# Rounding the FFN weights tile by tile in the first stage, spilled to DRAM, and an LN2 apply moved behind the last hidden group

## The chip, the cores and the metric

One Trainium2 chip, 8 cores, one program on all of them. The batch of 16 sequences is split, two sequences (8192 tokens) to a core; the cores don't talk to each other. The metric is the device time in microseconds of the slowest core.

## What is computed

Cut to what matters (x is [16, 4096, 1024], float32):

```python
# stage A: a gated state-space layer
u, gate = split(x @ W_in.T)                      # W_in [2048, 1024]
b_t = u @ W_state.T                              # 128 states
dt_t = min(softplus(u @ W_dt.T + b_dt), 10)
decay = clip(exp(-dt_t * rate), 0, 1)
h_t = decay * h_{t-1} + (1 - decay) * b_t        # along the sequence
z = (h @ W_C.T) * silu(gate) + x * D
x = layernorm(x + z @ W_out.T)
# stage B: a feed-forward layer in fixed point
wq = clip(round(w * 64), -128, 127) / 64         # both weights, biases too
xq = clip(round(x * 16), -128, 127) / 16
h = relu(clip(round((xq @ w1q.T + b1q) * 16), -128, 127) / 16)   # 4096 hidden
x = layernorm(x + h @ w2q.T + b2q)
```

## The kernel before

All activations lie transposed, channels on partitions. The program is written out by hand: Python loops append instructions to one list for each engine, in the order of the code, and each waits for counts of semaphores (`tm` counts PE's groups, `vd` DVE's operations, `sd` ACT's, the `q...` are DMAs). An engine works through its list in order. SP and POOL only issue DMAs, and a DMA's waits stand in the queue of the engine that issues it.

Matmuls go in groups (`mm_group`, lines 197 to 211: 8 or 32 matmuls into one PSUM bank). `take_bank` hands out the eight banks in turn, and PE waits until the last reader of that bank has freed it. Nearly all matmuls have line 209 (all but the last of a group) or 206 (the last), and all DMAs line 224, so they are told apart by their tiles.

Stage A, `for it in range(NTA + 1)`, 16 tiles of 512 tokens. PE's order in a tile: 8 groups for u (winT_sb), 1 for bt (wstT_sb), 1 for dt (wdtT_sb), 8 gate groups (winT_sb), 8 groups z_sb x woutT_sb of the tile before, 8 single matmuls y (hb_t x wcT_sb). ACT: copies of u, exp and ln for dt, then dec_t (waits for DVE's ld_t), then eight silus of the gate groups, which free their banks. DVE: ld_t (line 333), omd_t (340), c_t (345, reads bt's bank), the scan (353), hb_t (357), eight r_sb adds (388) of the tile before, eight ztmp (414) and eight z_sb (420). r_sb is stored to the DRAM tensor r1s from ACT's queue; xb is loaded three tiles ahead from POOL's queue, cast from float32 to bf16.

Between the stages the FFN weights are rounded (`stage_quant`, from line 446). They can't be loaded sooner, as w1q and w2q (64 KB of each partition apiece) overlay the weights and tiles of stage A. Sixteen rounds: SP loads 2 MB of float32 into wstage_a or wstage_b, DVE does three operations over 128x4096 (lines 458, 462, 466), the last into w1q or w2q. Two staging buffers; only the wait for the operation two rounds back stands ahead of a load.

Stage B, `for it in range(-1, NTB + 1)`, 32 tiles of 256 tokens in a pipeline of three: LN1 of tile it+1, the second matmul of tile it-1 (8 groups of 32, hq_sb x w2q), the first of tile it (32 groups of 8, xq_sb x w1q). The 32 groups go by fours (`gsub` 0 to 7): DVE reads four banks into htmp8b (706), rounds (713) and clamps into hq_sb (721). LN2 of tile it-1: after the matmuls of `gsub` 6 two tiny groups broadcast mean and inverse deviation over the partitions (row x ones_row, `emit_bcasts`), and DVE applies them (`emit_apply`, lines 552 and 558: eight operations that read the mean's bank, eight that read the other, into ob, which SP stores to outT). LN1 uses the same helper. Counted along the loop, the two banks of the LN2 broadcasts are the ones that the first and the second w2q group of the next iteration take.

Of the kernel before, what the change touches and what calls it, by code (L numbers as in the profile page):

```python
# [7 lines left out]
F32 = mybir.dt.float32  # L8
BF16 = mybir.dt.bfloat16
# [25 lines left out]
def build_nc(debug=False):  # L35
# [10 lines left out]
    vecs = nc.dram_tensor("vecs", [128, 64], F32, kind="ExternalInput").ap()  # L46
    outT = nc.dram_tensor("outT", [D, NTOK], F32, kind="ExternalOutput").ap()
    r1s = nc.dram_tensor("r1s", [D, NTOK], BF16, kind="Internal").ap()

    dbg = {}  # L50
    if debug:
# [21 lines left out]
    def sb(name, shape, dtype, region, at=None):  # L73
        if at is None:
            off = (ptr[region] + 31) // 32 * 32
            ptr[region] = off + nbytes_pp(shape, dtype)
        else:
            off = at
        assert off + nbytes_pp(shape, dtype) <= SB_TOP, (name, off)
        h = nc.alloc_sbuf_tensor_at(name, shape, dtype, offset=off)  # L80
        handles[name] = (h, off)
        return h
# [48 lines left out]
    sqb2 = sb("sqb2", [128, DC, TB], BF16, "B")  # L131

    _wsbase = handles["sp_t"][1]
    wstage = [
        sb("wstage_a", [128, HID], F32, "A", at=_wsbase),
        sb("wstage_b", [128, HID], F32, "A", at=_wsbase + HID * 4),
    ]
    wstage4 = [
        sb("wstage4_a", [128, 4, D], F32, "A", at=_wsbase),
        sb("wstage4_b", [128, 4, D], F32, "A", at=_wsbase + HID * 4),  # L140
    ]
    assert _wsbase + 2 * HID * 4 <= SB_TOP
    assert _wsbase >= handles["w2q"][1] + HC * D * 2, "staging overlaps w2q"
    assert ptr["A"] <= SB_TOP and ptr["B"] <= SB_TOP

    with contextlib.ExitStack() as st:
# [1 line left out]
        pb = [en(nc.psum_tensor(f"pb{i}", [128, 512], F32)) for i in range(8)]  # L148
        sems = {k: en(nc.semaphore(k)) for k in (
            "qw", "qx0", "qx1", "qx2", "qa0", "qa1", "qy0", "qy1", "qo",  # L150
            "qt0", "qt1", "qd", "tm", "sd", "vd")}

        prog = {e: [] for e in ENGS}
        cnt = {k: 0 for k in sems}
# [133 lines left out]
        load_xb(1)  # L288
        load_xb(2)

        for it in range(NTA + 1):
            t = it
            tp = it - 1
# [107 lines left out]
            if t < NTA:  # L401
                if debug and t == 1:
                    wait("V", "qd", dbgA_qs[0])
                y_groups = []
                for e in range(DC):
                    b, tv = mm_group(
                        [(wcT_sb[:, e * 128:(e + 1) * 128], hb_t[:, t % 2, :])],
                        full, pre_waits=[("vd", hb_vv)])
                    y_groups.append((b, tv))
                wait("V", "sd", silu_done[t])  # L410
                for e in range(DC):
                    b, tv = y_groups[e]
                    wait("V", "tm", tv)
                    vv = op("V", lambda E, b=b, e=e, p=t % 2: E.tensor_tensor(
                        out=ztmp8[:, e, :], in0=full(b), in1=sg[:, p, e, :],
                        op=ALU.mult), inc="vd")
                    free_bank(b, "vd", vv)
                wait("V", "vd", vv, selfdep=True)
                for e in range(DC):
                    vv = op("V", lambda E, e=e, p=t % 3: E.scalar_tensor_tensor(  # L420
                        out=z_sb[:, e, :], in0=xb[:, p, e, :],
                        scalar=vecs_sb[:, 2 + e:3 + e], in1=ztmp8[:, e, :],
                        op0=ALU.mult, op1=ALU.add), inc="vd")
                z_done[t] = vv
                if debug and t == 0:
                    dma("Y", "qd", dbg["xb0"].rearrange("(c p) t -> p c t", p=128),
                        xb[:, 0, :, :], pre=[("vd", z_done[0])])
                    dma("Y", "qd", dbg["w0"][:, :], winT_sb[:, 0, :],
                        pre=[("vd", z_done[0])])
                    dma("Y", "qd", dbg["u0"].rearrange("(c p) t -> p c t", p=128),  # L430
                        u_bf[:, 0, :, :], pre=[("sd", u_copy_done)])
                    dma("Y", "qd", dbg["dec0"][:, :], dec_t[:, 0, :],
                        pre=[("vd", scan_vd[0])])
                    dma("Y", "qd", dbg["h0"][:, :], h_t[:, 0, :],
                        pre=[("vd", scan_vd[0])])
                    dma("Y", "qd", dbg["z0"].rearrange("(c p) t -> p c t", p=128),
                        z_sb[:, :, :], pre=[("vd", z_done[0])])
# [6 lines left out]
        wq_loads = []
        first_stage = True

        def stage_quant(dst_ap, src_ap, ncols, si, shape4=False):
            nonlocal first_stage
            pre = list(endA) if first_stage else []
            if len(wq_loads) >= 2:  # L450
                pre.append(("vd", wq_loads[-2][1]))
            first_stage = False
            stg = wstage4[si] if shape4 else wstage[si]
            qv = dma("Y", "qt%d" % si, stg[:, 0:ncols] if not shape4 else stg[:, :, :],
                     src_ap, pre=pre)
            wait("V", "qt%d" % si, qv)
            sap = stg[:, :, :] if shape4 else stg[:, 0:ncols]
            v = op("V", lambda E, s=sap: E.tensor_scalar(
                out=s, in0=s, scalar1=64.0, scalar2=MAGIC,
                op0=ALU.mult, op1=ALU.add), inc="vd")  # L460
            wait("V", "vd", v, selfdep=True)
            v = op("V", lambda E, s=sap: E.tensor_scalar(
                out=s, in0=s, scalar1=MAGIC, scalar2=127.0,
                op0=ALU.subtract, op1=ALU.min), inc="vd")
            wait("V", "vd", v, selfdep=True)
            vv = op("V", lambda E, s=sap, d=dst_ap: E.tensor_scalar(
                out=d, in0=s, scalar1=-128.0, scalar2=1.0 / 1024.0,
                op0=ALU.max, op1=ALU.mult), inc="vd")
            wq_loads.append((qv, vv))

        for k in range(DC):
            stage_quant(w1q[:, k, :],
                        w1T.rearrange("(k p) h -> p k h", p=128)[:, k, :],
                        HID, k % 2)
        for k4 in range(HC // 4):
            stage_quant(w2q[:, 4 * k4:4 * k4 + 4, :],
                        w2T.rearrange("(k p) e -> p k e", p=128)[:, 4 * k4:4 * k4 + 4, :],
                        HID, k4 % 2, shape4=True)
        wq_done = wq_loads[-1][1]

        r1_load = [None] * NTB
        r1ld_free_T = [None] * NTB
# [4 lines left out]
        def load_r1(tb):  # L487
            assert r1_load[tb] is None, tb
            pre = []
            if tb < 3:  # L490
                pre += endA + [("vd", wq_loads[-1][1])]
            if tb >= 2:
                pre += [("tm", r1ld_free_T[tb - 2]), ("vd", r1ld_free_V[tb - 2])]
            src = r1s.rearrange("(c p) t -> p c t", p=128)[:, :, tb * TB:(tb + 1) * TB]
            r1_load[tb] = dma("Y", "qy%d" % (tb % 2), r1ld[:, tb % 2, :, :], src, pre=pre)

        load_r1(0)
        load_r1(1)
        prev_htmp_v = [wq_loads[-1][1]]
        prev_htmp_s = [0]  # L500

        def emit_sq1(n):
# [60 lines left out]
        for it in range(-1, NTB + 1):  # L563
# [4 lines left out]
            if do1:  # L568
                p1 = t1 % 2
                wait("T", "qy%d" % p1, r1_load[t1])  # L570
                wait("T", "vd", wq_done)
                if "sq1_sd" not in state[t1]:
                    emit_sq1(t1)
                src1 = [r1ld[:, p1, c, :] for c in range(DC)]
                dst1 = [x1_sb[:, p1, c, :] for c in range(DC)]
                bm1, tvm1 = mm_group([(ones_bf[:], src1[c]) for c in range(DC)],
                                     lambda b: row_slice(b, TB))
                bv1, tvv1 = mm_group([(ones_bf[:], sqb1[:, c, :]) for c in range(DC)],
                                     lambda b: row_slice(b, TB),
                                     pre_waits=[("sd", state[t1]["sq1_sd"])])  # L580
                r1ld_free_T[t1] = max(tvm1, tvv1)
                rows1_vd, sv1 = rows_and_s(bm1, bv1, tvm1, tvv1, rows1)
# [85 lines left out]
            def emit_ln2_rows():  # L668
                rows2_vd, sv2 = ln2_rows[0]
                return emit_bcasts(rows2, rows2_vd, sv2)  # L670
# [18 lines left out]
            if do2:  # L689
                p2 = t2 % 2  # L690
                hq_vd = None
                for gsub in range(HC // 4):
# [32 lines left out]
                    hq_sd = None  # L725
                    prev_htmp_v[0] = v
                    if gsub == 6 and do3:
                        emit_ln2_apply(emit_ln2_rows())
                state[t2]["hq_vd"] = v
            if 0 <= it + 2 < NTB and "sq1_sd" not in state[it + 2]:  # L730
                emit_sq1(it + 2)

# [85 lines left out]
```

How the kernel before makes its waits and increments, by code:

```python
        def wait(eng, sem, val, force=False, selfdep=False):  # L161
            if val is None or val <= 0:
                return
            if not force and not selfdep and own_sem.get(eng) == sem:
                return
            if not force and waited[eng].get(sem, 0) >= val:
                return
            waited[eng][sem] = max(waited[eng].get(sem, 0), val)
            emit(eng, lambda E, s=sems[sem], v=val: E.wait_ge(s, v))
# [4 lines left out]
        def op(eng, fn, inc=None, inck=1):  # L174
            if inc is None:
                emit(eng, fn)
                return None
            cnt[inc] += inck
            emit(eng, lambda E, f=fn, s=sems[inc], k=inck: f(E).then_inc(s, k))
            return cnt[inc]
```

## Time and profile before

| what | us |
|---|---|
| timed runs, median of 2 (3746.68 to 3749.43) | 3748.05 |
| profiled execution | 3614.97 |
| its span, first to last instruction of the slowest core (3) | 3613.4 |
| spans of the eight cores | 3600.4 to 3613.4 |
| PE / DVE / ACT busy in the span | 2887.8 / 2014.0 / 466.7 |

The page and all answers are of core 3. Times in a timeline are from the start of the span. PE is the matmuls, PEld the weight loads beside them, SPq the DMA issues of SP. The granted TensorE clock of the eight cores is 0.924 to 0.927 in the mean.

### The profile page before, as it was taken

The numbers are of one execution on the slowest core, as the hardware profiler recorded it, in microseconds if no ns is written. First come the engines' busy times: TensorE is split into PE (matmuls) and PEld (weight loads), VectorE is DVE, ScalarE is ACT, GpSimd is POOL, SyncE is SP. The second block draws the span as 40 slices with busy tenths as digits, with TensorE's granted clock in tenths as the row PEclk, the third lists the DMA queues.
The fourth block names the chain that finished last, engine by engine and source line by source line (L and its number), as shares of the span: only waits on it lengthen the run. The fifth ranks groups of instructions, "written<-read, shape, count | busy, mean of one in ns | idle before, by whom it ended". The sixth has DMA issues, their size and how long they took to land.

```text
span 3613.4 us, 55361 instructions; the slowest of 8 cores (3600.4 to 3613.4 us)
## 1 busy us (share of the span) xinstructions
PE 2887.8 (80%) x21120; PEld 2085.5 (58%) x21120; DVE 2014.0 (56%) x5836; ACT 466.7 (13%) x979; POOL 19.0 (1%) x26
## 2 busy tenths in 40 slices
PE   2999999991078888878888888878888788878887
PEld 1444444440056666666666666666666666666666
DVE  0344444335765666665555666665555666665555
ACT  1322222220010010000000010000000010000000
POOL 0000000000000000000000000000000000000000
PEclk9999999996589999999999999999999999999998
DMA  8122222215600000000000000000000000000000
GB/s 114 24 47 47 47 47 42 41 24 171 233 15 19 24 19 19 19 21 28 19 19 19 24 19 19 19 23 26 19 19 19 24 19 19 19 25 23 13 13 24
DMA packets 109811, 128.10 MB, mean 35 GB/s; under 512 B 3936, under 2 KB 102240, under 8 KB 108528
## 3 DMA queue, kind: packets, MB, share of 16 engines
q1 hardware_dynamic: 71936, 83.89, 7.1%
q0 software_dynamic: 20976, 23.89, 5.2%
q10 hardware_dynamic: 16640, 16.78, 1.9%
q8 instruction: 173, 2.83, 0.3%
q14 instruction: 86, 0.70, 0.1%
HBM read 98.07 MB, written 50.33 MB: 41 GB/s over the span
## 4 chain that ended last, share of the span: by engine, by line
PE 55%; DVE 35%; issue 5%; DMA 2%; another core or an unknown queue 2%; DVEq 1%; ACT 0%; ACTq 0%; SPq 0%
PE pb L209 49%; DVE htmp8b L706 8%; PE pb L206 6%; DVE htmp8b L713 5%; DVE hq_sb L721 5%; DVE x_sb L552 2%; DVE x_sb L558 2%; DVE ob L552 2%; DVE ob L558 2%; DVE htmp8b L651 2%; DVE htmp8b L646 2%; DVE xq_sb L657 2%; DMA wstage_a<-w1T 1%; DMA wstage_a<-w2T 1%
## 5 line engine op out<-in xcount | busy, mean ns | idle before, releaser
L209 PE MATMUL pb<-hq_sb,w2q 128*128 128x256 bf16 x7936 | 969.4, 285 | 272.2 <-DVE hq_sb L721 272.2
L209 PE MATMUL pb<-xq_sb,w1q 128*128 128x256 bf16 x7168 | 933.5, 277 | 182.6 <-DVE x_sb L558 54.3
L209 PEld LDWEIGHTS pb<-hq_sb,w2q 128*128 128x128 bf16 x7936 | 806.6, 102 | 415.8 <-issue 290.6
L209 PEld LDWEIGHTS pb<-xq_sb,w1q 128*128 128x128 bf16 x7168 | 693.6, 99 | 335.7 <-issue 247.9
L594 DVE SCALAR_TENSOR_TENSOR r_sb<-pb,b2q,x_sb 128x256 bf16<-128x256 f32 x256 | 123.8, 484 | 864.4 <-PE pb L206 864.4
L209 PE MATMUL pb<-xb,winT_sb 128*128 128x512 bf16 x1792 | 430.0, 380 | 63.6 <-DMA xb<-xT 63.6
L706 DVE TENSOR_SCALAR htmp8b<-pb,b1q 128x256 f32<-128x256 f32 x1024 | 424.6, 475 | 36.6 <-DVE hq_sb L721 32.6
L209 PEld LDWEIGHTS pb<-xb,winT_sb 128*128 128x128 bf16 x1792 | 174.9, 98 | 276.7 <-issue 69.9
L206 PE MATMUL pb<-xq_sb,w1q 128*128 128x256 bf16 x1024 | 283.0, 276 | 0.0
L721 DVE TENSOR_SCALAR hq_sb<-htmp8b 128x256 bf16<-128x256 f32 x1024 | 230.5, 288 | 28.2 <-DVE htmp8b L713 0.9
L713 DVE TENSOR_SCALAR htmp8b<-htmp8b 128x256 f32<-128x256 f32 x1024 | 230.5, 288 | 27.8 <-DVE htmp8b L706 0.5
L601 ACT ACTIVATE sqb<-r_sb 128x256 bf16<-128x256 bf16 x256 | 106.6, 416 | 937.0 <-DVE r_sb L594 937.0
L388 DVE TENSOR_TENSOR r_sb<-pb,xb 128x512 bf16<-128x512 f32 x128 | 88.5, 692 | 243.9 <-PE pb L206 243.9
L209 PE MATMUL pb<-z_sb,woutT_sb 128*128 128x512 bf16 x896 | 216.6, 382 | 9.5 <-DVE z_sb L420 9.5
L531 ACT ACTIVATE row<-row,cb_eps 1x256 f32<-1x256 f32 x64 | 32.5, 507 | 1418.2 <-DVE row L525 1405.2
L209 PEld LDWEIGHTS pb<-z_sb,woutT_sb 128*128 128x128 bf16 x896 | 88.1, 98 | 117.2 <-issue 13.0
L209 PE MATMUL pb<-r1ld,ones_bf 128*1 128x256 bf16 x224 | 31.1, 281 | 154.5 <-DMA r1ld<-r1s 154.5
L333 DVE TENSOR_SCALAR ld_t<-sp_t,negrate 128x512 f32<-128x512 f32 x16 | 7.8, 486 | 208.3 <-ACT sp_t L329 208.3
L312 ACT CAST u_bf<-pb 128x512 bf16<-128x512 f32 x128 | 75.0, 586 | 377.7 <-PE pb L206 377.7
L209 PEld LDWEIGHTS pb<-r1ld,ones_bf 128*1 128x1 bf16 x224 | 16.6, 85 | 166.6 <-issue 161.9
L206 PEld LDWEIGHTS pb<-xq_sb,w1q 128*128 128x128 bf16 x1024 | 101.8, 99 | 13.2
L507 ACT ACTIVATE sqb<-r1ld 128x256 bf16<-128x256 bf16 x256 | 81.4, 399 | 195.1 <-DMA r1ld<-r1s 195.1
(91 smaller groups left out, 1837.2 us busy)
## 6 DMA issues: line engine op xcount, KB each, us to landing
outT<-ob SPq DMA_DIRECT2D x32, 1024.0 KB, 4.5
xb<-xT POOLq DMA_DIRECT2D x16, 1024.0 KB, 14.0
r1s<-r_sb ACTq DMA_DIRECT2D x16, 1024.0 KB, 6.8
r1ld<-r1s SPq DMA_DIRECT2D x32, 512.0 KB, 4.2
wstage_a<-w1T SPq DMA_DIRECT2D x4, 2048.0 KB, 9.8
wstage_b<-w1T SPq DMA_DIRECT2D x4, 2048.0 KB, 10.3
wstage_a<-w2T SPq DMA_DIRECT2D x4, 2048.0 KB, 9.6
wstage_b<-w2T SPq DMA_DIRECT2D x4, 2048.0 KB, 8.5
```

Source lines behind the costliest of these rows:

```text
L206: E.matmul(o, l, r, **kw), inc="tm")
L209: E.matmul(o, l, r, **kw))
L312: sv = op("S", lambda E, b=b, e=e, p=par: E.copy(out=u_bf[:, p, e, :], in_=full(b)), inc="sd")
L388: vv = op("V", lambda E, b=b, e=e, p=parp, xp=tp % 3: E.tensor_tensor(out=r1_sb[:, p, e, :], in0=full(b), in1=xb[:, xp, e, :], op=ALU.add) ...
L507: sqv = op("S", lambda E, c=c, p=p: E.activation(out=sqb1[:, c, :], in_=r1ld[:, p, c, :], func=AF.Square), inc="sd")
L552: E.tensor_tensor(out=d, in0=s, in1=ln_slice(b, TB), op=ALU.subtract), inc="vd")
L558: E.tensor_tensor(out=d, in0=d, in1=ln_slice(b, TB), op=ALU.mult), inc="vd")
L594: r2_vd = op("V", lambda E, b=b, e=e, p=p3: E.scalar_tensor_tensor(out=r2_sb[:, e, :], in0=ln_slice(b, TB), scalar=b2q[:, e:e + 1], in1=x1 ...
L601: sq2_sds.append(op("S", lambda E, e=e: E.activation(out=sqb2[:, e, :], in_=r2_sb[:, e, :], func=AF.Square), inc="sd"))
L706: v = op("V", lambda E, b=b, hc=hc, j=j: E.tensor_scalar(out=htmp8b[:, j, :], in0=ln_slice(b, TB), scalar1=b1q16[:, hc:hc + 1], scalar2=16 ...
L713: v = op("V", lambda E, j=j: E.tensor_scalar(out=htmp8b[:, j, :], in0=htmp8b[:, j, :], scalar1=MAGIC, scalar2=MAGIC, op0=ALU.add, op1=ALU. ...
L721: v = op("V", lambda E, j=j, hc=hc: E.tensor_scalar(out=hq_sb[:, hc, :], in0=htmp8b[:, j, :], scalar1=127.0, scalar2=0.0, op0=ALU.min, op1 ...
```

## The change

It has two parts.

The rounding moves into stage A. 128 rounds on 128x512 tiles stand in for the 16: `emit_wq_stages(8)` comes after each tile's z_sb. The rounded bf16 goes to two new DRAM tensors, and after stage A two transfers bring them back whole: w1q from POOL's queue, w2q from SP's. The staging tiles lie where only stage B's tiles lay.

```diff
+        def emit_wq_stages(n):
+            for _ in range(n):
...
+                pre = []
+                if i >= 2:
+                    pre.append(("vd", wq_state["quant_vd"][i - 2]))
+                qv = dma("Y", "qt%d" % si, wstg[si][:, :], srcap, pre=pre)
+                wait("V", "qt%d" % si, qv)
+                if i >= 2:
+                    wait("V", "qws%d" % si, wq_state["out_q"][i - 2])
+                s = wstg[si][:, :]
...
+                v = op("V", lambda E, s=s, o=woutq[si][:, :]: E.tensor_scalar(
+                    out=o, in0=s, scalar1=-128.0, scalar2=1.0 / 1024.0,
+                    op0=ALU.max, op1=ALU.mult), inc="vd")
+                wq_state["quant_vd"].append(v)
+                oq = dma("Y", "qws%d" % si, dstap, woutq[si][:, :],
+                         pre=[("vd", v)])
+                wq_state["out_q"].append(oq)
...
                 z_done[t] = vv
+                emit_wq_stages(8)
...
+        spill_done = [("qws0", cnt["qws0"]), ("qws1", cnt["qws1"])]
+        w1_rl = dma("G", "qwr", w1q[:, :, :], w1qs[:, :, :],
+                    pre=endA + spill_done)
+        w2_rl = dma("Y", "qw2r", w2q[:, :, :], w2qs[:, :, :],
+                    pre=endA + spill_done)
...
                 wait("T", "qy%d" % p1, r1_load[t1])
-                wait("T", "vd", wq_done)
+                wait("T", "qwr", w1_rl)
+                wait("T", "qw2r", w2_rl)
```

The LN2 apply moves. Its broadcasts stay where they were on PE; its DVE operations go behind `gsub` 7:

```diff
                     if gsub == 6 and do3:
-                        emit_ln2_apply(emit_ln2_rows())
+                        ln2_bcasts = emit_ln2_rows()
                 state[t2]["hq_vd"] = v
+                if do3:
+                    emit_ln2_apply(ln2_bcasts)
```

SP in stage A, the start of its list in the changed kernel (line 225 is the DMA helper there; before, SP has no DMA in stage A):

```order
L225 DMA wstg_a<-w1T 128x512
L225 DMA w1qs<-woutq_a 128x512 [waits vd]
L225 DMA wstg_b<-w1T 128x512
L225 DMA w1qs<-woutq_b 128x512 [waits vd]
L225 DMA wstg_a<-w1T 128x512
```

Loads and spills alternate, each spill with a wait for DVE; a load has none of its own left.

DVE in stage A, first tile, from the scan on: before, and then in the changed kernel (there line 377 is ld_t, 464 is z_sb).

```order
L357 CAST hb_t<-h_t 128x512
L414 TENSOR_TENSOR ztmp_66<-pb,sg 128x512 x8
L420 SCALAR_TENSOR_TENSOR z_sb<-xb,vecs_sb,ztmp_66 128x512 x8
L333 TENSOR_SCALAR ld_t<-sp_t,negrate 128x512
L340 TENSOR_SCALAR omd_t<-dec_t 128x512
```

```order
L401 CAST hb_t<-h_t 128x512
L458 TENSOR_TENSOR ztmp_66<-pb,sg 128x512 x8
L464 SCALAR_TENSOR_TENSOR z_sb<-xb,vecs_sb,ztmp_66 128x512 x8
L319 TENSOR_SCALAR wstg_a<-wstg_a 128x512
L323 TENSOR_SCALAR wstg_a<-wstg_a 128x512
L327 TENSOR_SCALAR woutq_a<-wstg_a 128x512
...
L319 TENSOR_SCALAR wstg_b<-wstg_b 128x512
L323 TENSOR_SCALAR wstg_b<-wstg_b 128x512
L327 TENSOR_SCALAR woutq_b<-wstg_b 128x512
L377 TENSOR_SCALAR ld_t<-sp_t,negrate 128x512
```

Between z_sb and the next tile's ld_t now stand 24 operations, in eight rounds of three, each round behind a wait for its load.

DVE in stage B, the end of the first iteration that has an LN2 apply: before, and then in the changed kernel (723, 730, 738 are there the lines 706, 713, 721 of before, and 568, 574 the apply's 552, 558).

```order
L721 TENSOR_SCALAR hq_sb<-htmp8b 128x256 x4
L552 TENSOR_TENSOR ob<-r_sb,pb 128x256 x8
L558 TENSOR_TENSOR ob<-ob,pb 128x256 x8
L706 TENSOR_SCALAR htmp8b<-pb,b1q_47 128x256 x4
L713 TENSOR_SCALAR htmp8b<-htmp8b 128x256 x4
L721 TENSOR_SCALAR hq_sb<-htmp8b 128x256 x4
L515 TENSOR_SCALAR row_0_53<-pb 1x256
```

```order
L738 TENSOR_SCALAR hq_sb<-htmp8b 128x256 x4
L723 TENSOR_SCALAR htmp8b<-pb,b1q_47 128x256 x4
L730 TENSOR_SCALAR htmp8b<-htmp8b 128x256 x4
L738 TENSOR_SCALAR hq_sb<-htmp8b 128x256 x4
L568 TENSOR_TENSOR ob<-r_sb,pb 128x256 x8
L574 TENSOR_TENSOR ob<-ob,pb 128x256 x8
L531 TENSOR_SCALAR row_0_53<-pb 1x256
```

The sixteen operations of the apply changed places with the last twelve of the hidden layer. PE's own order is the same in both kernels.

## Rows read from the trace of the kernel before

**Rows 1.** The page's head, and busy tenths in 40 slices of 90.3 us.

```profile
span 3613.4 us, 55361 instructions; the slowest of 8 cores (3600.4 to 3613.4 us)
...
PE   2999999991078888878888888878888788878887
...
DVE  0344444335765666665555666665555666665555
...
DMA  8122222215600000000000000000000000000000
```

**Rows 2.** PE's waits: who waited for whom, us in total, times, longest.

```profile
PE pb L209 <- DVE hq_sb L721: 272.2, 32, 10.4
```

**Rows 3.** Timeline, one tile of stage A: start, us, engine, line, operation [idle before].

```profile
453.78 0.48 DVE L333 TENSOR_SCALAR ld_t<-sp_t,negrate 128x512 f32<-128x512 f32 x1 [11.87 <-ACT sp_t L329]
455.09 0.43 DVE L340 TENSOR_SCALAR omd_t<-dec_t 128x512 f32<-128x512 f32 x1 [0.83 <-ACT dec_t L337]
455.63 0.69 DVE L345 TENSOR_TENSOR c_t<-omd_t,pb 128x512 f32<-128x512 f32 x1
...
464.45 1.67 PE L209 MATMUL pb<-z_sb,woutT_sb 128*128 128x512 bf16 x7
...
466.52 0.69 DVE L388 TENSOR_TENSOR r_sb<-pb,xb 128x512 bf16<-128x512 f32 x1 [8.34 <-PE pb L206]
...
478.27 1.89 PE L206 MATMUL pb<-hb_t,wcT_sb 128*128 128x512 bf16 x8
...
479.99 1.67 PE L209 MATMUL pb<-xb,winT_sb 128*128 128x512 bf16 x7
...
484.11 5.39 DVE L420 SCALAR_TENSOR_TENSOR z_sb<-xb,vecs_sb,ztmp 128x512 bf16<-128x512 bf16 x8
```

**Rows 4.** Timeline of DVE and of PE, the last tile of stage A.

```profile
787.27 0.49 DVE L333 TENSOR_SCALAR ld_t<-sp_t,negrate 128x512 f32<-128x512 f32 x1 [11.87 <-ACT sp_t L329]
...
817.60 5.39 DVE L420 SCALAR_TENSOR_TENSOR z_sb<-xb,vecs_sb,ztmp 128x512 bf16<-128x512 bf16 x8
...
839.68 0.69 DVE L388 TENSOR_TENSOR r_sb<-pb,xb 128x512 bf16<-128x512 f32 x1 [1.03 <-PE pb L206]
...
823.14 3.15 PE L209 MATMUL pb<-z_sb,woutT_sb 128*128 128x512 bf16 x7 [9.49 <-DVE z_sb L420]
...
829.05 1.67 PE L209 MATMUL pb<-z_sb,woutT_sb 128*128 128x512 bf16 x7
```

**Rows 5.** Timeline of SP, DVE and PE in the gap between the stages.

```profile
846.64 0.39 SPq L224 DMA_DIRECT2D wstage_a<-w1T  x1
847.08 0.42 SPq L224 DMA_DIRECT2D wstage_b<-w1T  x1
864.00 0.33 SPq L224 DMA_DIRECT2D wstage_a<-w1T  x1
...
861.62 2.29 DVE L466 TENSOR_SCALAR w1q<-wstage_a 128x4096 bf16<-128x4096 f32 x1
...
994.06 1.65 PE L209 MATMUL pb<-r1ld,ones_bf 128*1 128x256 bf16 x7 [154.49 <-DMA r1ld<-r1s]
```

**Rows 6.** The page's DMA issues: count, KB each, median us from issue to landing.

```profile
r1s<-r_sb ACTq DMA_DIRECT2D x16, 1024.0 KB, 6.8
r1ld<-r1s SPq DMA_DIRECT2D x32, 512.0 KB, 4.2
wstage_a<-w1T SPq DMA_DIRECT2D x4, 2048.0 KB, 9.8
```

**Rows 7.** Windows of the gap: busy by engine, then PEclk, DMA share, GB/s.

```profile
846.00:857.00 11.00, 0.00 (x0) 0.00 (x0) 0.18 (x1) 0.00 (x0) 0.00 (x0) 0.50 0.81 267
...
871.00:874.00 3.00, 0.00 (x0) 0.00 (x0) 0.11 (x1) 0.00 (x0) 0.00 (x0) 0.50 0.90 300
...
846.00:989.00 143.00, 0.00 (x0) 0.00 (x0) 109.35 (x48) 0.00 (x0) 0.00 (x0) 0.50 0.68 235
```

**Rows 8.** Timeline of DVE and PE in stage B, where PE waits for hq_sb.

```profile
1060.95 4.86 PE L209 MATMUL pb<-hq_sb,w2q 128*128 128x256 bf16 x31 [4.50 <-DVE hq_sb L721]
...
2025.01 2.73 DVE L552 TENSOR_TENSOR ob<-r_sb,pb 128x256 f32<-128x256 bf16 x8
...
2030.50 1.65 DVE L706 TENSOR_SCALAR htmp8b<-pb,b1q 128x256 f32<-128x256 f32 x4
...
2034.31 6.25 PE L209 MATMUL pb<-hq_sb,w2q 128*128 128x256 bf16 x31 [8.58 <-DVE hq_sb L721]
...
2040.51 3.55 PE L209 MATMUL pb<-hq_sb,w2q 128*128 128x256 bf16 x31
```

More of the change, by code:

```diff
@@ L48, in build_nc @@
     r1s = nc.dram_tensor("r1s", [D, NTOK], BF16, kind="Internal").ap()
+    w1qs = nc.dram_tensor("w1qs", [128, DC, HID], BF16, kind="Internal").ap()
+    w2qs = nc.dram_tensor("w2qs", [128, HC, D], BF16, kind="Internal").ap()
     dbg = {}
@@ L133, in build_nc @@
     _wsbase = handles["sp_t"][1]
-    wstage = [
-        sb("wstage_a", [128, HID], F32, "A", at=_wsbase),
-        sb("wstage_b", [128, HID], F32, "A", at=_wsbase + HID * 4),
-    ]
-    wstage4 = [
-        sb("wstage4_a", [128, 4, D], F32, "A", at=_wsbase),
-        sb("wstage4_b", [128, 4, D], F32, "A", at=_wsbase + HID * 4),
-    ]
-    assert _wsbase + 2 * HID * 4 <= SB_TOP
-    assert _wsbase >= handles["w2q"][1] + HC * D * 2, "staging overlaps w2q"
+    wstg = [
+        sb("wstg_a", [128, 512], F32, "A", at=handles["sqb1"][1]),
+        sb("wstg_b", [128, 512], F32, "A", at=handles["sqb2"][1]),
+    ]
+    woutq = [
+        sb("woutq_a", [128, 512], BF16, "A", at=handles["htmp8b"][1]),
+        sb("woutq_b", [128, 512], BF16, "A", at=handles["htmp8b"][1] + 2048),
+    ]
     assert ptr["A"] <= SB_TOP and ptr["B"] <= SB_TOP
@@ L150, in build_nc @@
             "qw", "qx0", "qx1", "qx2", "qa0", "qa1", "qy0", "qy1", "qo",
-            "qt0", "qt1", "qd", "tm", "sd", "vd")}
+            "qt0", "qt1", "qws0", "qws1", "qwr", "qw2r", "qd",
+            "tm", "sd", "vd")}
         prog = {e: [] for e in ENGS}
@@ L289, in build_nc @@
         load_xb(2)
+        w1r = w1T.rearrange("(k p) h -> p k h", p=128)
+        w2r = w2T.rearrange("(k p) e -> p k e", p=128)
+        wq_stages = []
+        for k in range(DC):
+            for c0 in range(0, HID, 512):
+                wq_stages.append((w1r[:, k, c0:c0 + 512], w1qs[:, k, c0:c0 + 512]))
+        for k in range(HC):
+            for c0 in range(0, D, 512):
+                wq_stages.append((w2r[:, k, c0:c0 + 512], w2qs[:, k, c0:c0 + 512]))
+        wq_state = {"i": 0, "quant_vd": [], "out_q": []}
+        def emit_wq_stages(n):
+            for _ in range(n):
+                i = wq_state["i"]
+                if i >= len(wq_stages):
+                    return
+                wq_state["i"] += 1
+                si = i % 2
+                srcap, dstap = wq_stages[i]
+                pre = []
[6 more added lines that the diff above has]
+                s = wstg[si][:, :]
+                v = op("V", lambda E, s=s: E.tensor_scalar(
+                    out=s, in0=s, scalar1=64.0, scalar2=MAGIC,
+                    op0=ALU.mult, op1=ALU.add), inc="vd")
+                wait("V", "vd", v, selfdep=True)
+                v = op("V", lambda E, s=s: E.tensor_scalar(
+                    out=s, in0=s, scalar1=MAGIC, scalar2=127.0,
+                    op0=ALU.subtract, op1=ALU.min), inc="vd")
+                wait("V", "vd", v, selfdep=True)
+                v = op("V", lambda E, s=s, o=woutq[si][:, :]: E.tensor_scalar(
[5 more added lines that the diff above has]
+                wq_state["out_q"].append(oq)
         for it in range(NTA + 1):
@@ L438, in build_nc @@
                     dbgA_qs[0] = cnt["qd"]
+        emit_wq_stages(len(wq_stages))
         endA = [("tm", cnt["tm"]), ("vd", cnt["vd"]), ("sd", cnt["sd"]),
                 ("qa0", cnt["qa0"]), ("qa1", cnt["qa1"])]
[L444 to L479, printed above, removed]
+        spill_done = [("qws0", cnt["qws0"]), ("qws1", cnt["qws1"])]
[3 more added lines that the diff above has]
+                    pre=endA + spill_done)
         r1_load = [None] * NTB
@@ L490, in load_r1 @@
             if tb < 3:
-                pre += endA + [("vd", wq_loads[-1][1])]
+                pre += endA
             if tb >= 2:
@@ L498, in build_nc @@
         load_r1(1)
-        prev_htmp_v = [wq_loads[-1][1]]
+        wait("V", "qws0", cnt["qws0"])
+        wait("V", "qws1", cnt["qws1"])
+        prev_htmp_v = [cnt["vd"]]
         prev_htmp_s = [0]
```

## Prediction

> **What bounds the kernel now.** I read the busy slices first, then the waits of PE, then the timeline at four places. The slices show three parts [rows 1]. Up to about 840 us (stage A, 16 tiles of 512 tokens) PE is at 9 tenths and DVE at 3 to 4. From there to about 990 us PE stands still and DVE and the DMAs work: that is the rounding of the FFN weights. After it comes stage B, 32 tiles of 256 tokens, PE at 8 tenths and DVE at 5 to 6. PE's waits name one repeated stall in stage B: 272.2 us in 32 times before the first w2q matmul, ended by DVE's last hq_sb write [rows 2].
>
> In stage A the tile is PE's own. A tile's u matmuls start at 479.99; z_sb of the tile before is ready at 484.11 + 5.39 = 489.50, so 9.5 us into the tile [rows 3]. DVE then idles 11.87 us before ld_t and 8.3 us before the r_sb adds. From the ld_t of one tile (453.78) to the last ld_t of the stage (787.27, seven tiles on) it is 7 x 47.6 us, so a tile takes 47.6 us [rows 3, 4]. DVE has room there by busy time, but its room lies between waits that PE and ACT depend on.
>
> **The change part by part: rounding in stage A.** The 16 rounds on 128x4096 become 128 rounds on 128x512, eight after each tile's z_sb and before the next tile's ld_t. On SP each round is a load and then a spill, and the spill waits for the third rounding of the same round. The load of round i+1 is issued behind it. So although there are two buffers, a load never overlaps the rounding ahead of it: DVE waits for the whole flight of seven of the eight loads (the first is issued at the end of the tile before). The price P of one such round:
> - rounding done to SP's next issue: 0.1 (864.00 after 861.62 + 2.29), the spill's issue ahead of the load's: 0.44 (846.64 to 847.08) [rows 5];
> - flight L of a 256 KB load, which the trace doesn't show. Nearest rows: r1ld 512 KB 4.2 us, wstage 2048 KB 9.8 us [rows 6]. A straight line through these two gives 3.3. If time went by bytes alone it would be 9.8 / 8 = 1.2; above stands the 4.2 itself. I take 3.1, near the line and a little under it, since r1ld moves rows of 512 B and the new loads rows of 2 KB;
> - landing to DVE 0.1; three operations as large as L340's 0.43 [rows 3] with 0.1 between them: 1.5.
>
> P = 0.1 + 0.44 + 3.1 + 0.1 + 1.5 = 5.2 us. A batch of eight holds DVE 1.5 + 7 x 5.2 = 38 us instead of the 11.87 that were free.
>
> The Trainium skill (DMA: Bandwidth & Descriptors, Anatomy of one DMA) gives a fixed cost of about 2.0 us for a DMA plus its bytes at 436 GB/s, so 2.6 us for 256 KB. By that estimate P would be 4.7 and the sum below 56 us smaller. No row of this trace shows so small a load alone.
>
> What waits for DVE then: ACT stands at dec_t and every silu is behind it; PE's banks go round by eight, and the seventh gate group needs the bank of bt, which c_t frees. So PE does u, bt, dt and six gate groups and stops. The tile becomes: z_sb ready 9.5, batch 1.5 + 7P + 0.1, ld_t to the end of c_t 2.54 (453.78 to 455.63 + 0.69), handoff 0.1, two gate groups after a long idle, at the half clock: 5.9, as the two groups from 823.14 to 829.05 [rows 4], eight woutT groups 13.8 (464.45 to 478.27), eight y groups 1.7 (to 479.99) [rows 3]. That is 35.2 + 7P = 71.7 us instead of 47.6: +24.1 a tile, 15 times = +362. After the last tile nothing covers the batch: before, z_sb ends at 823.0 and the last r_sb add at 840.4, 17.4 us; now 38 + 8 adds x 0.79 = 44.3, so +27 [rows 4]. Stage A: +389 us. The bytes themselves (33.5 MB in, 16.8 MB out over 1200 us) are hidden; what costs is that the wait for them stands in DVE's queue.
>
> **The gap between the stages.** Before: from SP's first issue at 846.64 to PE's first matmul at 994.06, 147.4 us [rows 5]. All 16 rounds go. In their place 16.8 MB of bf16 come in by two transfers (POOL's queue and SP's), and PE waits for both. The loads of before reached 267 GB/s at a share of 0.81 and 300 at 0.90, and 235 over the gap [rows 7]: 56 to 71 us. I take 60, since two large transfers keep the engines fuller than the ping-pong did, and 3 for the r1ld behind them. 147 - 63 = -84 us. The Trainium skill (DMA: Bandwidth & Descriptors, Specifications) puts a core's share of HBM at some 358 GB/s: 47 us, 13 less; no window of this trace reaches that rate.
>
> **The moved apply in stage B.** Before, DVE ends the seventh group of hq_sb at 2025.0, does the two passes of the LN2 apply (8 x each, 5.5 us), and then the eighth group, 2030.50 to 2034.2; PE, idle since 2025.7, starts at 2034.31 after 8.58 us [rows 8]. Now the eighth group comes first; its matmuls end before PE falls idle at 2025.7, and DVE's first four operations on it take them in the order in which they end, so DVE hardly waits. But PE can't start when hq_sb is ready: the first w2q group takes the bank of the mean broadcast, which only the first pass of the apply frees. So PE waits for eighth group and first pass, and only the second pass (2.7 us) goes beside the first w2q group. That group takes at least the 3.55 us of 31 matmuls at full clock [rows 8], so the second group, which needs the other broadcast's bank, finds it free. The row operations of LN1 behind it are due four groups later, and outT's store goes out 4 us later with tens of us to spare. Gain 2.7 x 31 = -84 us; the most it could be is both passes, 5.5 x 31 = 170, if the bank weren't shared.
>
> Clock: in the gap, with PE idle, the granted clock is 0.50, the lower of its two levels [rows 7]. After 8.58 us idle the first 31 matmuls take 6.25 us, against 3.55 for the next 31; after the one idle of 4.50 us they take 4.86 [rows 8]. The new idle is 5.8 us, so the clock still falls, for a somewhat shorter slow start: I take 0.5 us x 31 = -15, with ends 0 and 84 (no slow start at all: 6.25 - 3.55 = 2.7 us each).
>
> **Sum.** +389 - 84 - 84 - 15 = +206 us on the profiled 3615: 3821. The median of the timed runs of before is 3748, 133 us above the profiled execution. Nothing in the page says where these come from, so I add the same 206 us there: 3954 us, +5.5%. In terms of P the net is 112 P - 380: it is zero at P = 3.4, and reaches 75 us (2%, about what a measurement of this kernel tells from no change) at P = 4.1.
>
> **Rivals.**
> 1. *Loads are short, so the time doesn't grow.* The place is the seven waits per tile for a 256 KB load. For it: DVE is only 3 to 4 tenths busy, and by bytes alone L is 1.2. Against: r1ld of only twice the bytes takes 4.2, and a load of four times r1ld's bytes takes 9.8, far less than four times as long [rows 6]. With L = 1.2, P is 3.3 and the net -7: 3741 us. It decides at L = 1.3; below 1.9 it is within 2%. 8%.
> 2. *The two buffers overlap after all*, so that DVE hardly waits (P near 1.6, batch 13 us). Then tiles stay at 47.6 and the gap's and stage B's gains stand alone: about -182, 3566 us. Against: SP's order has the spill, with its wait, ahead of the next load. 3%.
> 3. *Loads are slow.* xb's 2 MB cast load and the r1s store fly at the same time as the first rounds; r1s takes 6.8 us for its 1024 KB [rows 6]. With L = 4.2, P is 6.3, net +326: 4074 us. 15%.
> 4. *PE no longer drops its clock in stage B.* A further 84 - 15 = 69 us less: 3885 us. For it: the shorter idle; against: the 4.50 us idle was followed by slow matmuls too [rows 8]. 9%.
>
> **How the numbers follow.** The forecast has 65%. Its own spread is L from 2.3 to 3.8 (-90 to +78), reload 56 to 71 (-4 to +11), clock (-69 to +15). The range 3830 to 4065 leaves out rivals 1 and 2 and the far end of 3. Slower by over 2%: the forecast, 3 and 4, 89%; within 2%: the most of rival 1 and a mix of low ends, 7%; faster: rival 2 and a little of 1, 4%.
>
> **What would show it.** In the profile after: SP issues load and spill in turn about 5 us apart in bursts of eight; DVE waits some 3 us for each wstg; PE idles some 20 us before the seventh gate group of each tile, ended by c_t; tiles of about 72 us; a gap of about 63 us; stage B's stall near 5.9 us, ended by ob's first pass rather than hq_sb. It would be wrong if loads of 256 KB land in under 2 us, if a load goes out before the rounding ahead of it is done, or if PE passes the gate groups without c_t.

## The result and the profile after

| | before | changed |
|---|---|---|
| median of the timed runs, us | 3627.38 (10 runs) | 3827.88 (11 runs) |
| profiled execution, span | 3613.4 | 3821.9 |
| ratio of the times | | 1.0574, 95% interval 1.0552 to 1.0596 |

The change makes the kernel 5.7% slower; the forecast was 5.5%. In some executions the cores of one die or of both are granted a lower clock and take some per cent longer, as in both timed runs that stood ahead of the prediction (3748 us), and the ratios leave these out. Most executions of the kernel before take about 3615 us, as the profiled one did. So the forecast is best held against the result by its difference: +206 us were forecast, +208.5 is the difference of the two spans.

The page of the changed kernel, core 3 as before [rows 1]; the slices are 95.5 us now:

```profile
span 3821.9 us, 56533 instructions; the slowest of 8 cores (3807.0 to 3821.9 us)
...
PE   3766766766763388888888888888888888888888
...
DVE  0433433433433366566655666566655666566664
PEclk9888887888886599999999999999999999999999
DMA  7232432333322500000010001000010000000000
```

Stage A now reaches to about 1236 us, with PE at 6 to 7 tenths where it had 9, and DVE still at 3 to 4 tenths: neither is the bound. The stretch without PE has shrunk from some 150 us to under 60.

PE's waits [rows 2], us in total, times, longest:

```profile
PE pb L210 <- DVE c_t L389: 327.9, 15, 24.8
PE pb L210 <- DVE ob L568: 172.6, 29, 6.3
PE pb L210 <- DMA r1ld<-r1s: 88.6, 1, 88.6
...
PE pb L210 <- DVE hq_sb L738: 14.3, 3, 5.1
```

The 272.2 us for hq_sb are gone; 172.6 in 29 waits for the first pass of the apply (ob, line 568) stand in their place, and a new wait for c_t, 21.9 us in the mean in each of 15 tiles, outweighs what was won.

The new wait in the timeline: PE, then DVE, then SP, in one tile of stage A [rows 3].

```profile
708.80 1.67 PE L210 MATMUL pb<-xb,winT_sb 128*128 128x512 bf16 x7
...
732.16 3.15 PE L210 MATMUL pb<-xb,winT_sb 128*128 128x512 bf16 x7 [21.46 <-DVE c_t L389]
...
738.28 1.67 PE L210 MATMUL pb<-z_sb,woutT_sb 128*128 128x512 bf16 x7
```

```profile
713.46 0.43 DVE L319 TENSOR_SCALAR wstg_a<-wstg_a 128x512 f32<-128x512 f32 x1 [3.35 <-DMA wstg_a<-w2T]
...
714.52 0.43 DVE L327 TENSOR_SCALAR woutq_a<-wstg_a 128x512 bf16<-128x512 f32 x1
718.08 0.43 DVE L319 TENSOR_SCALAR wstg_b<-wstg_b 128x512 f32<-128x512 f32 x1 [3.13 <-DMA wstg_b<-w2T]
...
729.48 0.48 DVE L377 TENSOR_SCALAR ld_t<-sp_t,negrate 128x512 f32<-128x512 f32 x1
...
731.32 0.69 DVE L389 TENSOR_TENSOR c_t<-omd_t,pb 128x512 f32<-128x512 f32 x1
```

```profile
710.55 0.43 SPq L225 DMA_DIRECT2D wstg_a<-w2T  x1
715.02 0.32 SPq L225 DMA_DIRECT2D w2qs<-woutq_a  x1
715.39 0.42 SPq L225 DMA_DIRECT2D wstg_b<-w2T  x1
```

Read them together. The sixth gate group ends at 710.7 and PE stands still until 732.16. DVE has the load of 710.55 in hand at 713.46, rounds it until 714.95, and only then (715.02) does SP spill it and issue the next load, which DVE takes up at 718.08. DVE's wait ahead of most rounds is 3 to 4 us, and ld_t (729.48) comes after the last round, not after ACT's sp_t. The two gate groups that then run take 6.1 us at the lower clock (732.16 to 738.28), as forecast (5.9).

DMA issues [rows 6], and DVE's waits for them:

```profile
r1ld<-r1s SPq DMA_DIRECT2D x32, 512.0 KB, 4.9
wstg_a<-w1T SPq DMA_DIRECT2D x32, 256.0 KB, 2.9
...
w1qs<-woutq_a SPq DMA_DIRECT2D x32, 128.0 KB, 1.7
...
w2q<-w2qs SPq DMA_DIRECT2D x1, 51.3
w1q<-w1qs POOLq DMA_DIRECT2D x1, 53.6
```

```profile
DVE wstg_b L319 <- DMA wstg_b<-w1T: 131.2, 32, 7.3
DVE wstg_b L319 <- DMA wstg_b<-w2T: 123.2, 32, 7.0
DVE wstg_a L319 <- DMA wstg_a<-w1T: 86.1, 24, 4.7
DVE wstg_a L319 <- DMA wstg_a<-w2T: 85.0, 24, 4.6
```

The flight of 256 KB, which no row of before showed, is 2.9 us (2.8 to 3.1 in the four groups of loads). The waits are 425.5 us in 112, so 3.8 each, in seven of eight rounds as forecast (16 of the 64 wstg_a rounds, the first of each tile, don't wait).

The gap between the stages and a stall of stage B [rows 5, 7, 8]: SP, PE, and the window of the reload (busy by engine, PEclk, DMA share, GB/s).

```profile
1235.90 0.32 SPq L225 DMA_DIRECT2D w2q<-w2qs  x1
...
1292.35 1.65 PE L210 MATMUL pb<-r1ld,ones_bf 128*1 128x256 bf16 x7 [88.59 <-DMA r1ld<-r1s]
...
1828.73 5.75 PE L210 MATMUL pb<-hq_sb,w2q 128*128 128x256 bf16 x31 [5.93 <-DVE ob L568]
```

```profile
1236.00:1290.00 54.00, 0.00 (x0) 0.00 (x0) 0.00 (x0) 0.00 (x0) 0.55 (x1) 0.50 0.96 317
```

These rows split the difference of the spans without a rest:

| part | before | after | difference | forecast |
|---|---|---|---|---|
| start to the gap | 846.64 | 1235.90 | +389.3 | +389 |
| gap, to PE's first matmul | 147.4 | 56.5 | -91.0 | -84 |
| stage B, to the end | 2619.3 | 2529.5 | -89.8 | -99 |
| sum | | | +208.5 | +206 |

### The profile page after: what moved, and what is told of

Its sections match the earlier page's. It is cut to its first block, busy times and chain, and to the rows that moved or that the text cites. A ratio compares the mean times of both kernels' runs of the same rounds, so it can differ in the third digit from the quotient of the medians.

```text
span 3821.9 us, 56533 instructions; the slowest of 8 cores (3807.0 to 3821.9 us)
## 1 busy us (share of the span) xinstructions
PE 2930.8 (77%) x21120; PEld 2106.8 (55%) x21120; DVE 2067.5 (54%) x6172; ACT 463.9 (12%) x979; POOL 19.5 (1%) x27
## 4 chain that ended last, share of the span: by engine, by line
PE 51%; DVE 30%; DMA 9%; issue 4%; another core or an unknown queue 3%; SPq 1%; DVEq 1%; ACT 0%; ACTq 0%
PE pb L210 45%; PE pb L207 6%; DVE htmp8b L723 4%; DMA wstg_b<-w1T 3%; DMA wstg_b<-w2T 3%; DVE htmp8b L730 3%; DVE hq_sb L738 3%; DVE x_sb L574 2%; DVE x_sb L568 2%; DVE z_sb L464 2%; DVE ob L568 2%; DMA wstg_a<-w1T 2%; DMA wstg_a<-w2T 2%; DVE ztmp L458 2%
## 5 line engine op out<-in xcount | busy, mean ns | idle before, releaser
L210 PE MATMUL pb<-hq_sb,w2q 128*128 128x256 bf16 x7936 | 963.0, 284 | 187.0 <-DVE ob L568 172.6
L210 PE MATMUL pb<-xq_sb,w1q 128*128 128x256 bf16 x7168 | 955.1, 281 | 172.7 <-DVE x_sb L574 54.4
L210 PEld LDWEIGHTS pb<-xq_sb,w1q 128*128 128x128 bf16 x7168 | 708.3, 101 | 324.5 <-issue 225.5
L210 PE MATMUL pb<-xb,winT_sb 128*128 128x512 bf16 x1792 | 460.8, 400 | 393.1 <-DVE c_t L389 327.9
L207 PE MATMUL pb<-xq_sb,w1q 128*128 128x256 bf16 x1024 | 287.8, 281 | 0.0
L319 DVE TENSOR_SCALAR wstg_b<-wstg_b 128x512 f32<-128x512 f32 x64 | 27.3, 427 | 254.4 <-DMA wstg_b<-w1T 131.2
L319 DVE TENSOR_SCALAR wstg_a<-wstg_a 128x512 f32<-128x512 f32 x64 | 27.2, 425 | 171.1 <-DMA wstg_a<-w1T 86.1
L207 PEld LDWEIGHTS pb<-xq_sb,w1q 128*128 128x128 bf16 x1024 | 103.4, 101 | 14.6
L207 PE MATMUL pb<-xb,winT_sb 128*128 128x512 bf16 x256 | 100.5, 393 | 0.0
## 6 DMA issues: line engine op xcount, KB each, us to landing
xb<-xT POOLq DMA_DIRECT2D x16, 1024.0 KB, 16.1
```

Source lines behind the costliest of these rows:

```text
L207: E.matmul(o, l, r, **kw), inc="tm")
L210: E.matmul(o, l, r, **kw))
```

## The experiments

Seven kernels ran, and one of them twice. Ratios are to the kernel before.

**1. The apply alone.** The kernel before with one edit:

```diff
                     if gsub == 6 and do3:
-                        emit_ln2_apply(emit_ln2_rows())
+                        ln2_bcasts = emit_ln2_rows()
                 state[t2]["hq_vd"] = v
+                if do3:
+                    emit_ln2_apply(ln2_bcasts)
```

> The kernel before with only the apply moved behind the eighth group. My theory: the second pass of the apply leaves PE's path, 2.7 us in each of 31 iterations, and the slow start is a little shorter, 84 to 90 us in all: about 3525 us where before has some 3615 (ratio 0.975). PE's stall ahead of the w2q matmuls is 5.9 us, ended by ob's first pass. Rival: stage B became shorter for another reason that came with the other part (other timing of the reloaded weights, the emptier DVE queue); then this kernel stays within 10 us of before.

Measured: 3525.24 us, ratio 0.9763 (0.9746 to 0.978). PE's waits in this kernel:

```profile
PE pb L209 <- DVE ob L552: 173.0, 29, 6.3
```

The 272.2 us became 173.0, ended by the first pass. Stage B, from PE's first matmul to the end, takes 2530.7 us, 88.7 less than before, where both changes together gave 89.8: the whole of stage B's gain belongs to the moved apply. By itself this half of the change is worth 2.4%.

**2 and 3. The rounding alone.** The changed kernel with the opposite edit, the apply back behind `gsub` 6.

> The changed kernel with the apply back between the seventh and the eighth group. My theory: the two parts add up, stage A +389 us, the gap -91 us, nothing in stage B: 3915 us, ratio to before 1.082. Rival: the parts help or hurt each other (the moved apply shifts the clock or the stores): away from 3915 by more than 15 us.

Measured: 3962.34 us, without a ratio to before. It ran once more:

> The same kernel as e2_rounds_only, a second time, since the first was disturbed in every run. Theory: both parts add up, 3915 us, ratio 1.082, PE's wait for c_t 328 us in 15, its wait for hq_sb 272 us in 32. Rival as before: away from 3915 by more than 15 us.

Measured the second time: 3925.61 us, ratio 1.085 (1.0831 to 1.0869). Expected were 3915 and 1.082. In the trace PE waits 330.8 us for c_t in 15 times, as expected, and 237.6 us for hq_sb in 32, where 272 were expected; its w2q matmuls took 298 ns in the mean there instead of 285, which probably accounts for the shorter wait. The two parts add up within some 10 us; what these 10 us are isn't known.

**4. Loads issued one round ahead.** The same bytes, operations and places; only SP's order changes, so that spill i is followed by the load of round i+2 into the buffer just rounded.

```diff
-                pre = []
-                if i >= 2:
-                    pre.append(("vd", wq_state["quant_vd"][i - 2]))
-                qv = dma("Y", "qt%d" % si, wstg[si][:, :], srcap, pre=pre)
-                wait("V", "qt%d" % si, qv)
+                while wq_state["loads"].__len__() < min(i + 2, len(wq_stages)):
+                    wq_load()
+                wait("V", "qt%d" % si, wq_state["loads"][i])
...
                 wq_state["out_q"].append(oq)
+                if i + 2 < len(wq_stages):
+                    wq_load()
```

> The changed kernel, but SP issues the load of round i+2 right behind the spill of round i, so that one load is always in flight while DVE rounds. Same bytes, same DVE work, same place. My theory: the wait for a load in DVE's queue is the whole cost; a buffer's cycle is 1.5 us of rounding + 3.5 us of issue and flight for two rounds, so a batch takes about 18 us instead of 38, c_t comes 2 us after PE runs out of gate groups, and a tile takes about 50 us instead of 72: 3475 us in all. Rival: the bytes or DVE's 24 operations cost the time (the loads take longer when they overlap, or DVE is the bound); then tiles stay above 60 us and the whole above 3650.

Measured: ratio 0.9892 (0.9812 to 0.9971), and 3524.91 us in the execution that was profiled, the fastest of four, where the changed kernel has 3823. SP's first issue of the gap comes at 938.38, 297.5 us sooner than in the changed kernel. So some 300 us of the +389 were the order of two instructions on SP. DVE in one batch, and PE's wait:

```profile
703.21 0.43 DVE L325 TENSOR_SCALAR wstg_a<-wstg_a 128x512 f32<-128x512 f32 x1 [2.21 <-DMA wstg_a<-w2T]
...
704.93 0.43 DVE L325 TENSOR_SCALAR wstg_b<-wstg_b 128x512 f32<-128x512 f32 x1 [0.22 <-DMA wstg_b<-w2T]
...
717.72 0.48 DVE L385 TENSOR_SCALAR ld_t<-sp_t,negrate 128x512 f32<-128x512 f32 x1
```

```profile
PE pb L210 <- DVE c_t L397: 52.8, 15, 5.0
```

The loads fly over each other now, and of two waits one is nearly gone. The rival (bytes or DVE's operations are the cost) is out for these 300 us. But the whole came 50 us later than I expected: I had reckoned a wait of 2 us and no slow start behind it. The wait is 3.5 us in the mean, and even that is followed in 13 of 15 tiles by a gate group that runs slow in part or whole (up to 3.15 us for 7 matmuls instead of 1.67), so a tile takes 53 us, not 50.

**5. Two more banks.** One line in the changed kernel, ahead of the w2q groups:

```diff
                 r2_vds = []
                 sq2_sds = []
+                bank_rr[0] += 2
```

> The changed kernel, with the bank counter moved on by two ahead of the w2q groups, so that the first one doesn't take the bank of the LN2 mean broadcast. My theory: PE's stall of 5.9 us is ended by the bank, so it falls to 3.1 us, ended by hq_sb: 2.8 x 31 = 87 us less, 3738 us; if an idle of 3.1 us no longer lowers the clock, up to 65 us more, 3673. Rival: the bank is a coincidence, PE needs something else at that time (LN1's rows, the store): 3825, no change.

Measured: ratio 1.0354 (1.0307 to 1.0401), from two executions of 3730.82 and 3746.62 us, 3739 in the mean, as the theory had it without a faster clock. On core 1 stage B takes 2442.1 us, 86.8 less than on the same core of the changed kernel. PE's waits and a stall on core 1:

```profile
PE pb L210 <- DVE c_t L389: 326.0, 15, 24.2
PE pb L210 <- DVE hq_sb L739: 100.4, 30, 4.6
...
PE pb L210 <- DVE ob L568: 14.5, 2, 7.8
```

```profile
1876.30 4.87 PE L210 MATMUL pb<-hq_sb,w2q 128*128 128x256 bf16 x31 [3.28 <-DVE hq_sb L739]
```

The wait for ob fell from 172.6 to 14.5 and is now for hq_sb, 3.3 us each. So it was the bank of the mean broadcast that kept half of the moved work on PE's path. The full clock didn't come back: after 3.28 us idle the next 31 matmuls still take 4.87 us here, and up to 6.46 in other iterations, where 3.55 is full speed.

**6. Half as many rounds, twice as wide.** Same bytes and elements; 512 KB a load.

```diff
-            for c0 in range(0, HID, 512):
+            for c0 in range(0, HID, 1024):
...
-                emit_wq_stages(8)
+                emit_wq_stages(4)
```

> The changed kernel with 64 rounds of 1024 columns, four a tile, instead of 128 of 512. Same bytes, same elements on DVE, half as many waits. My theory: the flight of a load is mostly a fixed time (r1ld's 512 KB took 4.2 us, 256 KB took 2.9), so a round costs some 6.3 us instead of 5.1, a batch 21 us instead of 38, PE's wait for c_t falls from 21.9 to about 5 us, a tile from 71 to 54 us: 3550 us in all. Rival: the flight goes by bytes (5.8 us for 512 KB): then the batch is about 29 us, a tile 62 us and the whole above 3650.

Measured: ratio 0.9929 (0.9896 to 0.9962), and 3580 to 3589 us in eight of ten executions, some 33 above the expectation. DMA issues of the page, and PE's wait on core 1:

```profile
wstg_a<-w1T SPq DMA_DIRECT2D x16, 512.0 KB, 4.2
...
wstg_a<-w2T SPq DMA_DIRECT2D x16, 512.0 KB, 3.6
```

```profile
PE pb L210 <- DVE c_t L389: 106.5, 15, 10.3
```

Twice the bytes take 3.6 to 4.3 us in the four groups of loads instead of 2.8 to 3.1, so more than half of a flight is a fixed time, and halving the number of waits takes away two thirds of PE's wait. That wait is 7.1 us, not 5: on core 1 DVE waits 233.3 us in 48 rounds, 4.9 each, and three operations of 0.69 us follow, so a round takes 7.1 us where the expectation had 6.3. The 2.1 us more in 15 tiles are the most of the 33 us.

**7. No loads.** After the first two rounds DVE rounds what lies in the two staging tiles; the spills and the reload stay. The weights of the feed-forward layer are therefore not the true ones.

```diff
-                qv = dma("Y", "qt%d" % si, wstg[si][:, :], srcap, pre=pre)
+                if i < 2:
+                    qv = dma("Y", "qt%d" % si, wstg[si][:, :], srcap, pre=pre)
+                else:
+                    qv = cnt["qt%d" % si]
...
-                    out=s, in0=s, scalar1=64.0, scalar2=MAGIC,
+                    out=s, in0=s, scalar1=f, scalar2=MAGIC,
```

> The changed kernel without the loads of w1T and w2T after the first two rounds: DVE rounds what lies in the two staging tiles again (its first factor then 1 instead of 64), and the spills and the reload stay. Leaves out the true weights of the second layer, so it shows the time alone. My theory: DVE's 24 operations a tile take 12.8 us, 1 us more than the idle time that was free there, so PE never waits for c_t and a tile is at 47.6 us again; stage A's +389 us fall to under +10: 3440 us. Rival: DVE's work, the spills or their bytes carry a part of the cost; then a tile stays clearly above 48 us, and the whole above 3500.

Measured: 3442.91 us, ratio 0.9517 (0.9497 to 0.9538), where 3440 were expected. PE waits for c_t only 2.2 us in all. SP's first issue of the gap:

```profile
851.80 0.32 SPq L225 DMA_DIRECT2D w2q<-w2qs  x1
```

That is 5 us after before's 846.64, with all 384 operations and all spills in stage A. DVE's work and the bytes that go out are hidden; of the +389 us, some 384 come with the loads. This kernel also leaves out the bytes that come in, so that the wait and not the bytes is the cost is shown by experiments 4 and 8, which keep them.

**8. All together.** From the changed kernel: loads ahead (4), two banks (5), four rounds behind hb_t and four behind z_sb, and the reload in halves with PE's waits put where the weights are first read.

```diff
+                emit_wq_stages(4)
                 gate_groups = []
...
-                emit_wq_stages(8)
+                emit_wq_stages(4)
...
+        for q, eng, dst, src, a, b in (
+                ("qwr", "G", w1q, w1qs, 0, DC // 2), ("qwr2", "Y", w1q, w1qs, DC // 2, DC),
+                ("qw2r", "G", w2q, w2qs, 0, HC // 2), ("qw2r2", "Y", w2q, w2qs, HC // 2, HC)):
+            reload[q] = dma(eng, q, dst[:, a:b, :], src[:, a:b, :],
+                            pre=endA + spill_done)
```

> All that the runs point to in one kernel: loads issued ahead as in e3, four rounds after hb_t and four after z_sb in place of eight after z_sb, the two banks of e4, and the reload in halves on both queues, w1q first, with PE waiting for w1q ahead of the first w1q group and for w2q ahead of the first w2q group only. Theory: tiles at 47.6 us (four rounds take some 8.5 us, the two idle stretches of DVE are 11.9 and 8.3 us), so stage A costs nothing; the gap falls to about 31 us (-116), stage B -187 as in e4: 3315 us, ratio 0.917. Rival: the loads ahead of hb_t's rounds or their spills meet PE's or ACT's chain and tiles stay above 49 us, or w2q isn't back in time for the second iteration: above 3350.

Measured: 3323.29 us, ratio 0.9184 (0.9169 to 0.9198), 8.2% faster than before and 13% faster than the changed kernel; 3315 us were expected. Its head and slices, and DVE around ld_t in stage A:

```profile
span 3321.1 us, 56563 instructions; the slowest of 8 cores (3308.5 to 3321.1 us)
...
PE   1999999998488888888888888988888888889887
```

```profile
509.07 0.49 DVE L385 TENSOR_SCALAR ld_t<-sp_t,negrate 128x512 f32<-128x512 f32 x1 [3.52 <-ACT sp_t L381]
...
556.67 0.49 DVE L385 TENSOR_SCALAR ld_t<-sp_t,negrate 128x512 f32<-128x512 f32 x1 [2.87 <-ACT sp_t L381]
```

ld_t waits for ACT again, with 3 us to spare, and a tile takes 47.6 us as in the kernel before. SP's first issue of the gap comes at 854.77, 8 us later than in the kernel before, with all loads, spills and rounding in stage A. The reload is only partly hidden. PE waits 13.7 us for the first r1ld and 22.4 us for the second, whose 512 KB were issued at 855.2, just ahead of the reload, and landed at 892.0, some 37 us later. The third, issued at 875.49, took 40.6 us, the longest of the 32:

```profile
861.04 1.65 PE L210 MATMUL pb<-r1ld,ones_bf 128*1 128x256 bf16 x7 [13.72 <-DMA r1ld<-r1s]
...
892.10 1.65 PE L210 MATMUL pb<-r1ld,ones_bf 128*1 128x256 bf16 x7 [22.37 <-DMA r1ld<-r1s]
```

## Why the prediction was right

By its own steps:

- **A load never overlaps the rounding ahead of it.** Right, and shown: with only SP's order changed, some 300 us went away (4), without loads 384 (7), and with loads ahead and the rounds split between two places all but 8 (8).
- **The price of a round**, P = 5.2. SP's spills from 704.84 to 729.64 are 4.96 us apart in one tile, and over all tiles it is 3.8 of waiting + 1.5 of rounding = 5.3. L was taken as 3.1 and is 2.9. The line through r1ld and wstage gave 3.3: loads of other sizes were a good guide here, since more than half of the flight is a fixed time (6). The estimate from the Trainium skill (DMA: Bandwidth & Descriptors, Anatomy of one DMA) was 2.6; the measured 2.9 lies between it and the value taken. The Trainium skill gives that fit for DMAs that GpSimd issues, which the prediction didn't say; these loads are issued by SP.
- **PE stops ahead of the seventh gate group and waits for c_t**, +24.1 a tile. Right: 21.9 us of wait in 15 tiles, and the start at the lower clock.
- **The tail of stage A**, +27. Stage A as a whole came out at +389.3 against +389. Such closeness is luck: up to the end of the last z_sb (822.99 before, 1187.92 now) it is +364.9 where +362 was forecast, and behind it +24.3 where +27 was, and the two misses cancel. In the tail the eight r_sb adds take 4.87 us, as they stand back to back, where 8 x 0.79 = 6.3 was reckoned:

```profile
1182.53 5.39 DVE L464 SCALAR_TENSOR_TENSOR z_sb<-xb,vecs_sb,ztmp 128x512 bf16<-128x512 bf16 x8
...
1225.93 4.87 DVE L432 TENSOR_TENSOR r_sb<-pb,xb 128x512 bf16<-128x512 f32 x8
```

- **The gap**, -84, measured -91.0. The reload was mis-sized by some 7 us: it ran at 317 GB/s, above the best window of before (300), where 60 us for 16.8 MB are 280. The 358 GB/s of the Trainium skill (DMA: Bandwidth & Descriptors, Specifications) weren't reached over the transfer.
- **The apply**, -84. Right in size and in mechanism: stalls of 5.93 us ended by ob's first pass, the waits ahead of the w2q groups 85.2 us shorter in all (272.2 to 187.0), and the bank is the cause (5).
- **The clock term**, -15. This one failed, in size where it was looked for and in sign over the stage. The first 31 matmuls take 5.6 us in the mean after 5.9 us idle. The 6.25 of rows 8 was one iteration; in before they take 4.8 to 6.4, 5.8 in the mean, so the slow start is nearly the same, and the upper end of the term, 2.7 us each, was too high too. The busy time of the w2q matmuls fell only from 969.4 to 963.0 us:

```profile
L210 PE MATMUL pb<-hq_sb,w2q 128*128 128x256 bf16 x7936 | 963.0, 284 | 187.0 <-DVE ob L568 172.6 <-DVE hq_sb L738 14.3
```

  Over all of stage B PE's busy time, the number behind the length of these windows, didn't fall but rose by 8.4 us (before, then changed):

```profile
994.10:3613.40 2619.30, 2134.68 (x17664) 1748.29 (x17664) 1598.87 (x5312) 245.30 (x641) 0.00 (x0) 0.93 0.06 20
...
1292.40:3821.90 2529.50, 2143.06 (x17664) 1763.01 (x17663) 1601.61 (x5312) 245.70 (x640) 0.00 (x0) 0.93 0.07 21
```

  What rose are the w1q matmuls, from 277 to 281 ns each. Behind three short waits of 1.4 to 1.8 us for LN1 the granted clock now falls a second time in most iterations. Away from the stall ahead of the w2q groups it fell 15 times in the 32 iterations of before, and falls 30 times now (13 to 16 and 30 to 32 on the eight cores; 27 to 31 with the apply alone). The same point of an iteration, before and changed (PEclk is the third number from the end):

```profile
2080.30:2083.70 3.40, 3.40 (x33) 3.05 (x32) 3.03 (x12) 3.13 (x10) 0.00 (x0) 1.00 0.00 0
...
1874.30:1877.60 3.30, 3.30 (x17) 2.35 (x16) 2.94 (x11) 3.05 (x10) 0.00 (x0) 0.50 0.00 0
```

  A slower PE waits less for DVE in turn (for htmp8b 26.1 us in all instead of 41.9), so that stage B still came within 10 us of its forecast. Why the clock falls here more often with the apply moved is open.

- **The rivals.** Short loads: L would have had to be under 1.3 for them to decide. Overlapping buffers: SP's rows exclude it, and even with loads issued ahead (4) the kernel is 90 us shorter than before by its span (3523.4), not the 182 of this rival. Slow loads: outT's landing rose to 5.5 and xb's to 16.1 us, but the new loads' median stayed at 2.8 to 3.1. Full clock in stage B: excluded even at 3.3 us idle.

The step that could have gone wrong unnoticed is the base. The 133 us between the profiled execution and the first two timed runs were left unexplained and added; they belong to those two runs, and the absolute 3954 us is 3% high for it, while the difference holds. For the same reason the measured 3828 lies just under the range of 3830 to 4065; counted from the 3748 that it was built on, the range is +82 to +317 us, and +208.5 lies well inside. The short form of the sum, 112 P - 380, is 4 us off: 206 - 112 x 5.2 is -376, which moves none of its conclusions.

## What to carry to other kernels

A wait for a DMA in an engine's queue holds back everything behind it for the whole flight, however idle that engine looks by busy share, unless the load was issued early enough. Two buffers only help if the next load is issued ahead of whatever waits for the present one; read it off the issuing queue's order. Work moved into another engine's idle time must fit the single idle stretches, not their sum, and its data must be there when the stretch begins. And where PSUM banks go round by a counter, work that is put off holds its bank: look which group takes that bank next.

## What the runs showed of the hardware

Figures of loads and stores are medians, from issue to landing.

- A load of 256 KB in 128 rows of 2 KB lands after 2.8 to 3.1 us, 512 KB in rows of 4 KB after 3.6 to 4.3 (experiment 6), and a store of 128 KB to DRAM after 1.7.
- The granted clock falls in short idles. After 3.3 us without matmuls (experiment 5) the next 31 take 4.8 us or more in every iteration, where 3.55 is full speed; after waits of 2.2 to 5.0 us for c_t (experiment 4) the next gate group ran slow in 13 of 15 tiles, and at full speed in two, behind 2.5 and 3.3 us. Making a stall shorter, from 8.5 to 5.9 and to 3.3 us, gave back the idle time and little of the slow start: 31 matmuls took 5.8, 5.6 and 5.2 us in the mean.
- Eight cores at once read bf16 rows of 64 KB at 310 to 324 GB/s each over the 52 to 54 us of their reloads (16.8 MB from the first issue to the last landing), more than the 267 and 300 GB/s that the float32 loads reached in their best windows [rows 7].
- A small load in flight together with large ones on two queues takes far longer: 37 and 40.6 us for 512 KB that else take 4.2 (experiment 8).
